# Local and cross attention in one Trainium2 kernel: the values become the stationary operand of the local attention, and reciprocals are taken over a row's heads alone

## The chip, the core and the metric

The kernel is written by hand for one core of a Trainium2 chip: every engine (TensorE or PE, VectorE or DVE, ScalarE or ACT, GpSimd or POOL, SyncE or SP) has its own instruction list, and the lists meet at semaphores. TensorE's weight loads are shown apart, as PEld. The metric is the device time in microseconds of the whole program, median of several runs.

## What is computed

The input is 8 sequences of 512 tokens by 512 channels, float32. First a cross attention to 77 context rows (16 heads of 32), then two layers of local attention (8 heads of 64, window 256) and gated MLP. Cut to what matters here:

```python
# cross attention, per head of 32:  softmax(q k^T / sqrt(32), masked) v
attn = softmax(where(mask, neg_inf, sim)); out = einsum('bhqk,bhkd->bhqd', attn, v)
# local attention, per head of 64 and block of 128 queries (up to 384 keys):
q = l2norm(q) * qs;  k = l2norm(k) * ks;  q, k = rotary_xpos(q, k)
sim = einsum('bhwid,bhwjd->bhwij', q * 8.0, k)
attn = softmax(where(mask, -max, sim));  out = einsum('bhwij,bhwjd->bhwid', attn, v)
x = x + out.reshape(b, n, 512) @ wo
```

## The kernel before

The program runs five blocks one after the other: cross attention, local attention, MLP, local attention, MLP. Each block goes over the 8 sequences, and the work of the next sequence is started inside the present one. A loop body holds two sequences, and the last two stand outside the loop.

**Local attention** (`local_attention_block`). A sequence has 4 query blocks `q` of 128 tokens and 8 heads, so 32 items `i`; an item has 128, 256 or 384 keys (q = 0, 1, and 2 or 3). Every engine walks through steps `t` from 0 to `LAST_STEP` in the same way:

- TensorE computes the scores of items t and t+1 at every even step (`scores`, L863, into two banks `s_bank`). It transposes the probabilities of item t-3 (`transposed_probs`, L869) and multiplies those of item t-5 with the values (`weighted_values`, L883). In that product the transposed probabilities (128 x 128) are the stationary operand and 64 columns of `v` the moving one. A float32 product is issued as two instructions in the trace, each with a weight load, so a block of 128 keys costs two of them; a transpose costs one.
- VectorE adds the mask, copies the scores to `score` and takes the row maximum in one operation (`tops`, L1010), then makes `minus_top` from it with a second, tiny operation on one column (L1013). `score` has two buffers, so `tops` of item i waits for the exponentials of item i-2.
- ScalarE takes the exponentials with their row sums (`exponentials`, L937), 8 heads giving the sums of a block.
- The copy of transposed probabilities out of `t_bank` goes to ScalarE for even items (L943) and to VectorE for odd ones (L1019).
- `finished` (L1024, L1027) takes 8 reciprocals per row and multiplies the block of outputs with them. TensorE then transposes it ("To", L843), ScalarE and VectorE split it in two float32r parts (`oT_hi` L929, `oT_lo` L984), and "o" multiplies it with `wo` by 12 products of 512 columns (L19 to L21). VectorE adds it to `z` (L987).

Between these stands a list of larger pieces, `ORDER`, with the step at which each is issued: "q2" is the q projection of block 2 (12 products of 512 columns), "Tk2" the transposes of its k part (L839), "Th0'" and other names with a prime belong to the next sequence. They share two banks `gen`. GpSimd rotates q and k (`turn`, L778 to L794), of which the last steps are a power (L790) and a scaling (L794); "Tk" waits for them.

**Cross attention** (`cross_attention_block`). 16 items of 4 heads each, 30 steps. Here the values are the stationary operand already (L378, 32 columns per head, the four heads in four column groups of the array). The sums' reciprocals are taken on VectorE over 512 columns, each head's sum being read 32 times (L528), at steps 6, 10, 14 and 18. TensorE transposes them ("Ti", L343), ScalarE copies them, and VectorE scales the output with them (L536).

The MLP blocks are not touched.

## Time and profile before

| what | us |
|---|---|
| median of 3 runs | 3941.79 |
| lowest, highest | 3940.18, 3948.78 |
| profiled execution | 3941.23 |
| its span, first to last instruction | 3939.4 |
| cross attention block, about | 0 to 599 |
| local attention, layers 0 and 1, about | 599 to 1459, 2288 to 3146 |
| MLP, layers 0 and 1, about | 1459 to 2288, 3146 to 3939 |

The profile shows one execution. In the page's groups of instructions "busy" is the union of a group's intervals and "mean" the duration of one. Matmuls overlap in the array, so a duration of one is longer than the time it takes from the engine: what counts is from one start to the next. A bracket at the end of a timeline row is idle time of that engine before the row, with what ended it. A row of busy time by stretch gives the stretch in us, its length, the busy time of PE, PEld, DVE, ACT and POOL with their instructions in brackets, TensorE's granted clock as a share of 2.4 GHz (its lower level is 1.2 GHz, 0.5), and the share of the DMA engines and GB/s.

### The profile page before, as it was taken

How to read it: one execution, taken by the hardware profiler on the slowest of the kernel's cores; microseconds unless marked ns; L12 is line 12 of the kernel's file. 1: busy time of each engine (PE TensorE's matmuls, PEld its weight loads, DVE VectorE, ACT ScalarE, POOL GpSimd, SP SyncE). 2: the span in 40 equal slices, each digit the busy share in tenths (PEclk: the TensorE clock that was granted, in tenths of full speed). 3: DMA queues.
4: the chain of work that ended last, by engine and by line, in shares of the span. 5: the costliest groups of instructions: out<-in, count | busy, mean ns of one | idle time of the engine just before them, and what ended most of it. 6: DMA issues, size and time to landing. Idle time of an engine off the chain costs nothing. (4 is left out here: it accounts for less than half of the span.)

```text
span 3939.4 us, 53652 instructions
## 1 busy us (share of the span) xinstructions
PE 3608.6 (92%) x18464; PEld 2788.8 (71%) x18464; DVE 1864.7 (47%) x4082; ACT 1301.5 (33%) x3076; POOL 863.9 (22%) x753
## 2 busy tenths in 40 slices
PE   7888886999999978999999969999999689999998
PEld 5666665777777756777777757777777577777776
DVE  5676674555555544333233255555555443333332
ACT  3444453444444431111111134444444311111111
POOL 1111104333233325000000043332333250000000
PEclk9999997999999988999999989999999899999999
DMA  2101102000000013000000020000000131111111
GB/s 77 66 34 43 59 33 85 20 23 22 23 22 22 12 44 88 27 28 27 27 27 27 11 84 20 23 22 23 22 22 12 46 86 27 27 27 27 27 31 18
DMA packets 105973, 137.06 MB, mean 35 GB/s; under 512 B 21994, under 2 KB 50650, under 8 KB 105708
## 3 DMA queue, kind: packets, MB, share of 16 engines
q1 hardware_dynamic: 101100, 125.29, 9.7%
q0 software_dynamic: 4608, 8.39, 1.4%
q8 instruction: 147, 2.41, 0.3%
q14 instruction: 118, 0.97, 0.1%
HBM read 83.33 MB, written 50.33 MB: 34 GB/s over the span
## 5 line engine op out<-in xcount | busy, mean ns | idle before, releaser
L19 PE MATMUL up_mlp<-hT_hi_mlp,w_hi_mlp 128*128 128x512 f32 (+1 forms) x1408 | 563.4, 400 | 17.9 <-DVE hT_lo_mlp L1363 11.0
L20 PE MATMUL up_mlp<-hT_lo_mlp,w_hi_mlp 128*128 128x512 f32 (+1 forms) x1408 | 560.9, 398 | 0.0
L21 PE MATMUL up_mlp<-hT_hi_mlp,w_lo_mlp 128*128 128x512 f32 (+1 forms) x1408 | 560.4, 398 | 0.0
L1371 DVE SCALAR_TENSOR_TENSOR u_mlp<-up_mlp,b_col_mlp,gelu_mlp 128x512 f32<-128x512 f32 (+1 forms) x176 | 132.1, 751 | 886.7 <-ACT gelu_mlp L1314 886.7
L1314 ACT ACTIVATE gelu_mlp<-up_mlp,b_col_mlp 128x512 f32<-128x512 f32 (+1 forms) x176 | 120.9, 687 | 1023.7 <-PE up_mlp L21 1023.6
L937 ACT ACTIVATE prob_att<-score_att,minus_top_att,rnorm_att 128x384 f32<-128x384 f32 (+2 forms) x512 | 320.4, 626 | 419.3 <-DVE minus_top_att L1013 408.4
L883 PEld LDWEIGHTS o_bank_att<-v_att,probT_att 128*128 128x128 f32 x2304 | 326.3, 205 | 114.6 <-issue 105.7
L1010 DVE CUSTOM_DVE_ANT_0 score_att<-s_bank_att,mask_att 128x384 f32<-128x384 f32 (+2 forms) x512 | 231.4, 452 | 264.4 <-PE s_bank_att L863 204.2
L883 PE MATMUL o_bank_att<-v_att,probT_att 128*128 128x64 f32 x2304 | 356.0, 287 | 0.1
L19 PE MATMUL gen_att<-w_hi_att,hT_hi_att 128*128 128x512 f32 x768 | 323.1, 421 | 35.8 <-ACT raw_att L922 19.0
L778 POOL TENSOR_TENSOR rot_cos_att<-raw_att,tab_att 128x512 f32<-128x512 f32 x128 | 164.2, 1283 | 850.0 <-ACT raw_att L922 850.0
L19 PEld LDWEIGHTS up_mlp<-hT_hi_mlp,w_hi_mlp 128*128 128x128 f32 (+1 forms) x1408 | 262.4, 186 | 94.7 <-DVE hT_lo_mlp L1363 14.5
L21 PEld LDWEIGHTS up_mlp<-hT_hi_mlp,w_lo_mlp 128*128 128x128 f32 (+1 forms) x1408 | 262.4, 186 | 69.8
L863 PE MATMUL s_bank_att<-kT_att,qT_att 64*128 64x384 f32 (+2 forms) x1024 | 266.7, 498 | 48.1 <-DVE top_att L1010 35.5
L20 PEld LDWEIGHTS up_mlp<-hT_lo_mlp,w_hi_mlp 128*128 128x128 f32 (+1 forms) x1408 | 262.6, 187 | 67.4
L20 PE MATMUL gen_att<-w_lo_att,hT_hi_att 128*128 128x512 f32 x768 | 308.2, 401 | 0.0
L21 PE MATMUL gen_att<-w_hi_att,hT_lo_att 128*128 128x512 f32 x768 | 307.8, 401 | 0.0
L19 PE MATMUL acc_mlp<-w_hi_mlp,u_hi_mlp 128*128 128x512 f32 (+1 forms) x704 | 281.8, 400 | 4.4 <-DVE u_lo_mlp L1375 4.4
L20 PE MATMUL acc_mlp<-w_lo_mlp,u_hi_mlp 128*128 128x512 f32 (+1 forms) x704 | 279.3, 397 | 0.0
L21 PE MATMUL acc_mlp<-w_hi_mlp,u_lo_mlp 128*128 128x512 f32 (+1 forms) x704 | 277.6, 394 | 0.0
L869 PE MATMUL t_bank_att<-ident,prob_att 128*128 128x128 f32 x1152 | 230.1, 293 | 0.0
L863 PEld LDWEIGHTS s_bank_att<-kT_att,qT_att 64*128 64x128 f32 x1024 | 109.3, 202 | 138.4 <-DVE top_att L1010 69.7
(152 smaller groups left out, 6268.5 us busy)
## 6 DMA issues: line engine op xcount, KB each, us to landing
z_att<-z SPq DMA_DIRECT2D x16, 1024.0 KB, 5.6
y<-z_att SPq DMA_DIRECT2D x64, 256.0 KB, 2.0
y_mlp<-y SPq DMA_DIRECT2D x16, 1024.0 KB
w_raw_mlp<-in_L_ffn_w_dram SPq DMA_DIRECT2D x60, 256.0 KB, 3.5
x_cross<-in_x_dram SPq DMA_DIRECT2D x8, 1024.0 KB, 5.8
out_dram<-x_cross SPq DMA_DIRECT2D x32, 256.0 KB, 2.1
z<-z_cross SPq DMA_DIRECT2D x32, 256.0 KB, 2.1
z<-y_mlp SPq DMA_DIRECT2D x32, 256.0 KB, 2.2
```

Of the source, the lines that this page charges most:

```text
L19: pe.matmul(out, lhs_hi, rhs_hi, start=first, stop=False)
L20: pe.matmul(out, lhs_hi, rhs_lo, start=False, stop=False)
L21: return pe.matmul(out, lhs_lo, rhs_hi, start=False, stop=last)
L778: pool.tensor_tensor(rot_cos[:, m, :].rearrange("p (h d) -> p h d", d=DH), raw[:, m, :].rearrange("p (h d) -> p h d", d=DH), tab[:, 2 * m, ...
L863: pe.matmul(s_bank[i % 2][:, 0:N], qT[rows, h // 2, q * P:(q + 1) * P], kT[rows, h // 2, (q + 1) * P - N:(q + 1) * P], start=True, stop=Tr ...
L869: mm = pe.transpose(t_bank[i % 2][:, b * P:(b + 1) * P], prob[:, i % 4, b * P:(b + 1) * P], ident[:, :])
L883: mm = pe.matmul(o_bank[q % 2][:, h * DH:(h + 1) * DH], probT[:, i % 2, b * P:(b + 1) * P], v[:, q + 1 - blocks + b, h * DH:(h + 1) * DH], ...
L937: act.activation(prob[:, i % 4, 0:N], score[:, i % 2, 0:N], ACT.Exp, bias=minus_top[:, i % 4:i % 4 + 1], scale=rnorm[:, q, h:h + 1], accum ...
L1010: dve.tensor_tensor_reduce(score[:, i % 2, 0:N], s_bank[i % 2][:, 0:N], mask[:, KEYS - N:KEYS], 1.0, -3e38, ALU.add, ALU.max, top[:, i % 4 ...
L1314: act.activation(gelu[0:r, :], bank[pair_of(p, place(c, after == 0)) + 1][0:r, :], ACT.Gelu, bias=b1_col[0:r, 1, c:c + 1]).then_inc(gelu_d ...
L1371: dve.scalar_tensor_tensor(out=u[0:r, :], in0=bank[pair_of(p, place(c, last))][0:r, :], scalar=b1_col[0:r, 0, c:c + 1], in1=gelu[0:r, :], ...
```

## The change

In the local attention:

- `weighted_values` handles two heads at once, at even steps (items t-6 and t-5). The values (128 keys x 64 columns) are now stationary and 128 columns of transposed probabilities move. The even head writes partitions 0 to 63 and the odd one 64 to 127 of the same 128 columns, so the output comes out transposed. `probT` has 4 buffers.
- "To" is gone. In its place the reciprocals, 8 per row, are spread to 512 columns by a copy on VectorE (`inverted`), transposed ("Ti"), copied by ScalarE, and multiplied with the output bank (`scaled`). The two-part split then reads SBUF (`split`), at steps 15, 23, 31, 39 on ScalarE and 16, 24, 32, 40 on VectorE.
- The maximum becomes a minimum: the k tables and the mask have their sign turned, and the one VectorE operation also multiplies by `rnorm` (`lows`). Its result is used as it is, and the operation on one column goes away.
- VectorE reads both score banks of a pair at the even step. `score` has 4 buffers, so it waits for the exponentials of item i-4.
- `ORDER` is changed: "o" comes 1 to 3 steps later, and the last one at step 41.

In the cross attention VectorE takes 16 reciprocals per row, and GpSimd spreads them to 512 columns (`spread`).

```diff
+            def spread(n, q):
+
+                pool.wait_ge(reciprocal_done, n * J + (q + 1))
+                wait_alone(pool, consts, oT_done, n * J + (q + 1))
+                pool.tensor_scalar(inverse[:, q % 2, :].rearrange("p (h d) -> p h d", d=DH),
+                                   reciprocal[:, q % 2, :].unsqueeze(2).to_broadcast([P, HEADS, DH]), 1.0, 1.0,
+                                   ALU.mult, ALU.mult).then_inc(inverse_done, 1)
...
-                dve.reciprocal(inverse[:, q % 2, :].rearrange("p (h d) -> p h d", d=DH),
-                               total[:, q % 2, :].unsqueeze(2).to_broadcast([P, HEADS, DH])).then_inc(inverse_done, 1)
+                dve.reciprocal(reciprocal[:, q % 2, :], total[:, q % 2, :]).then_inc(reciprocal_done, 1)
...
-             (11, "Tk2"), (15, "To0"), (17, "o0"), (17, "v3"), (18, "Tq3"), (18, "Tk3"), (22, "To1"),
-             (24, "Th0'"), (24, "o1"), (24, "Th1'"), (24, "Th2'"), (26, "Th3'"), (26, "q0'"), (28, "k0'"),
-             (30, "To2"), (31, "q1'"), (32, "o2"), (33, "Tq0'"), (33, "v0'"), (34, "Tk0'"), (37, "k1'"),
-             (38, "To3"), (38, "v1'"), (40, "o3")]
+             (11, "Tk2"), (12, "Ti0"), (15, "v3"), (18, "Tq3"), (18, "Tk3"), (19, "o0"), (20, "Ti1"),
+             (24, "Th0'"), (25, "Th1'"), (25, "Th2'"), (26, "Th3'"), (26, "q0'"), (27, "o1"), (28, "k0'"),
+             (28, "Ti2"), (31, "q1'"), (33, "Tq0'"), (33, "v0'"), (34, "Tk0'"), (35, "o2"), (36, "Ti3"),
+             (37, "k1'"), (38, "v1'"), (41, "o3")]
...
-                    mm = pe.matmul(o_bank[q % 2][:, h * DH:(h + 1) * DH], probT[:, i % 2, b * P:(b + 1) * P],
-                                   v[:, q + 1 - blocks + b, h * DH:(h + 1) * DH], start=(b == 0), stop=(b == blocks - 1))
+                    for e in range(2):
+                        mm = pe.matmul(o_bank[q % 2][e * DH:(e + 1) * DH, m * P:(m + 1) * P],
+                                       v[:, q + 1 - blocks + b, (2 * m + e) * DH:(2 * m + e + 1) * DH],
+                                       probT[:, (i + e) % 4, b * P:(b + 1) * P], start=(b == 0), stop=(b == blocks - 1))
...
-                dve.tensor_tensor_reduce(score[:, i % 2, 0:N], s_bank[i % 2][:, 0:N], mask[:, KEYS - N:KEYS], 1.0, -3e38,
-                                         ALU.add, ALU.max, top[:, i % 4:i % 4 + 1]).then_inc(top_done, 1)
-                dve.wait_ge(top_done, n * ITEMS + (i + 3))
-                dve.scalar_tensor_tensor(out=minus_top[:, i % 4:i % 4 + 1], in0=top[:, i % 4:i % 4 + 1], scalar=-1.0,
-                                         in1=rnorm[:, q, h:h + 1], op0=ALU.mult, op1=ALU.mult).then_inc(minus_top_done, 1)
+                dve.tensor_tensor_reduce(score[:, i % 4, 0:N], s_bank[i % 2][:, 0:N], mask[:, KEYS - N:KEYS],
+                                         rnorm[:, q, h:h + 1], 3e38, ALU.add, ALU.min, low[:, i % 4:i % 4 + 1])\
+                   .then_inc(low_done, 1)
...
+                dve.reciprocal(reciprocal[:, q % 2, :], total[:, q % 2, :]).then_inc(reciprocal_done, 1)
+                wait_alone(dve, consts, reciprocal_done, n * J + (q + 1))
+                dve.tensor_copy(inverse[:, q % 2, :].rearrange("p (h d) -> p h d", d=DH),
+                                reciprocal[:, q % 2, :].unsqueeze(2).to_broadcast([P, HEADS, DH])).then_inc(inverse_done, 1)
...
+                dve.tensor_tensor(oT[:, q % 2, :], o_bank[q % 2][:, :], inverseT[:, q % 2, :], ALU.mult).then_inc(oT_done, 1)
...
-                    if t < ITEMS:
-                        tops(n, t)
+                    if t < ITEMS and t % 2 == 0:
+                        lows(n, t)
+                        lows(n, t + 1)
```

How the order moves at three places. First TensorE before, in a pair of steps with 384 keys (the second scores of the pair, the product with the values of one item, a transpose set, the "To" transposes of the output, and then the odd step):

```order
L863 MATMUL s_bank_att<-kT_att,qT_att 128x384
L883 MATMUL o_bank_att<-v_att,probT_att 128x64 x3
L869 MATMUL t_bank_att<-ident,prob_att 128x128 x3
L898 REGISTER_ALU
L843 MATMUL gen_att<-ident,o_att 128x128 x4
L883 MATMUL o_bank_att<-v_att,probT_att 128x64 x3
L869 MATMUL t_bank_att<-ident,prob_att 128x128 x3
```

And such a pair now:

```order
L875 MATMUL s_bank_att<-kT_att,qT_att 128x384
L872 REGISTER_ALU
L875 MATMUL s_bank_att<-kT_att,qT_att 128x384
L899 MATMUL o_bank_att<-probT_att,v_att 64x128 x6
L882 MATMUL t_bank_att<-ident,prob_att 128x128 x3
L879 REGISTER_ALU
L882 MATMUL t_bank_att<-ident,prob_att 128x128 x3
```

The six products of a pair stand together behind the scores, and the odd step has transposes alone.

Next VectorE before, in an odd and the following even step with 384 keys (the ISA rows are the fused operation of `tops` or `lows` and the reading of its accumulator):

```order
L1010 ISA score_att,top_att<-s_bank_att,mask_att 128x384
L1010 ISA top_att 128x1
L1012 REGISTER_ALU
L1013 SCALAR_TENSOR_TENSOR minus_top_att<-top_att,rnorm_att 128x1
L1024 RECIPROCAL inverse_att<-total_att 128x8
L1025 REGISTER_ALU
L1027 TENSOR_TENSOR o_att<-o_bank_att,inverse_att 128x512
L1010 ISA score_att,top_att<-s_bank_att,mask_att 128x384
L1010 ISA top_att 128x1
L1013 SCALAR_TENSOR_TENSOR minus_top_att<-top_att,rnorm_att 128x1
L1019 COPY probT_att<-t_bank_att 128x384
```

And now:

```order
L1040 COPY probT_att<-t_bank_att 128x384
L1081 REGISTER_ALU
L1031 REGISTER_ALU
L1033 ISA score_att,low_att<-s_bank_att,mask_att,rnorm_att 128x384
L1033 ISA low_att 128x1
L1033 ISA score_att,low_att<-s_bank_att,mask_att,rnorm_att 128x384
L1033 ISA low_att 128x1
```

The two readings of a pair stand side by side, and nothing on one column comes between them.

Last ScalarE at the end of a sequence, before ("k1'", the high part of block 3's output, "v1'", the next sequence's first exponentials):

```order
L921 ACTIVATE square_att<-gen_att 128x512
L922 ACTIVATE raw_att<-gen_att 128x512
L952 REGISTER_ALU
L929 ACTIVATE oT_hi_att<-gen_att 128x4x128
L952 REGISTER_ALU
L924 ACTIVATE v_att<-gen_att 128x512
L952 REGISTER_ALU
L935 ISA
L937 ACTIVATE prob_att,total_att<-score_att,minus_top_att,rnorm_att 128x128
```

And now:

```order
L940 ACTIVATE square_att<-gen_att 128x512
L941 ACTIVATE raw_att<-gen_att 128x512
L980 REGISTER_ALU
L943 ACTIVATE v_att<-gen_att 128x512
L953 REGISTER_ALU
L954 ACTIVATE oT_hi_att<-oT_att 128x512
L980 REGISTER_ALU
```

The high part of block 3's output, which "o3" needs, now stands behind the copy of "v1'".

## Rows read from the trace of the kernel before

**Rows 1.** Busy time by stretch: cross attention, first local attention.
```profile
0.00:599.00 599.00, 503.68 (x3296) 367.63 (x3296) 395.47 (x650) 265.68 (x787) 82.53 (x134) 0.94 0.15 53
599.00:1459.00 860.00, 787.69 (x4288) 605.69 (x4288) 460.43 (x1252) 379.17 (x932) 306.79 (x234) 0.93 0.08 26
```

**Rows 2.** Timeline, TensorE, local attention: start, us, engine, line, operation.
```profile
1004.39 0.50 PE L869 MATMUL t_bank_att<-ident,prob_att 128*128 128x128 f32 x3
1004.73 0.78 PE L883 MATMUL o_bank_att<-v_att,probT_att 128*128 128x64 f32 x6
1005.35 0.50 PE L869 MATMUL t_bank_att<-ident,prob_att 128*128 128x128 f32 x3
1005.77 1.15 PE L863 MATMUL s_bank_att<-kT_att,qT_att 64*128 64x384 f32 x4
1006.86 0.88 PE L883 MATMUL o_bank_att<-v_att,probT_att 128*128 128x64 f32 x6
1007.57 0.50 PE L869 MATMUL t_bank_att<-ident,prob_att 128*128 128x128 f32 x3
```

**Rows 3.** Timeline, TensorE, cross attention.
```profile
227.42 0.65 PE L378 MATMUL o_bank_cross<-probT_cross,v_cross 77*32 77x128 f32 x16
228.00 0.66 PE L368 MATMUL t_bank_cross<-ident,prob_cross 128*77 128x128 f32 x4
```

**Rows 4.** Waits over the whole span: total us, times, longest.
```profile
PEld s_bank_att L863 <- DVE top_att L1010: 69.7, 70, 2.5
...
PE s_bank_att L863 <- DVE top_att L1010: 35.5, 34, 2.1
...
PE gen_att L839 <- POOL turned_att L794: 27.2, 12, 7.8
```

**Rows 5.** Line L1013 of the local attention: duration ns min/median/max.
```profile
L1013 DVE SCALAR_TENSOR_TENSOR minus_top_att<-top_att,rnorm_att x512: 159/160/1197, 641.9 to 3112.1; 128x1 f32<-128x1 f32 x171
```

**Rows 6.** Timelines of VectorE, GpSimd and TensorE at one long L1013.
```profile
977.79 1.12 DVE L1013 SCALAR_TENSOR_TENSOR minus_top_att<-top_att,rnorm_att 128x1 f32<-128x1 f32 x1
...
977.63 1.27 POOL L784 TENSOR_TENSOR turned_att<-rot_cos_att,rot_sin_att 128x512 f32<-128x512 f32 x1
...
978.40 0.70 PE L863 MATMUL s_bank_att<-kT_att,qT_att 64*128 64x256 f32 x2
981.13 0.79 PE L863 MATMUL s_bank_att<-kT_att,qT_att 64*128 64x256 f32 x2 [2.04 <-DVE top_att L1010]
```

**Rows 7.** Groups by line and form, ScalarE: busy us, mean ns, idle before.
```profile
L937 ACT ACTIVATE prob_att<-score_att,minus_top_att,rnorm_att 128x384 f32<-128x384 f32 x256 | 181.3, 708 | 181.8 <-DVE minus_top_att L1013 176.2 <-PE t_bank_att L869 5.4
...
L943 ACT ACTIVATE probT_att<-t_bank_att 128x384 f32<-128x384 f32 x128 | 62.7, 490 | 67.0 <-PE t_bank_att L869 67.0
```

**Rows 8.** Timelines of ScalarE, VectorE and TensorE at a sequence's end.
```profile
1054.95 0.60 ACT L924 ACTIVATE v_att<-gen_att 128x512 f32<-128x512 f32 x1 [2.65 <-PE gen_att L21]
...
1053.71 0.68 DVE L984 TENSOR_TENSOR oT_lo_att<-gen_att,oT_hi_att 128x512 fp32r<-128x512 f32 x1
...
1054.75 0.39 PE L19 MATMUL gen_att<-w_hi_att,oT_hi_att 128*128 128x512 f32 x1
```

**Rows 9.** Timelines of TensorE and VectorE at two reciprocals of cross attention.
```profile
212.70 0.53 PE L359 MATMUL s_bank_cross<-k_diag_cross,qT_cross 128*128 128x308 f32 x1 [1.48 <-ACT prob_cross L435]
...
217.97 3.34 DVE L528 RECIPROCAL inverse_cross<-total_cross 128x512 f32<-128x512 f32 x1
...
221.91 0.66 PE L314 MATMUL gen_cross<-ident,hn_cross 128*128 128x128 f32 x4 [1.00 <-DVE hT_lo_cross L496]
223.38 0.96 PE L359 MATMUL s_bank_cross<-k_diag_cross,qT_cross 128*128 128x308 f32 x2 [0.81 <-ACT prob_cross L435]
```

**Rows 10.** Timeline, VectorE, local attention: the small reciprocal.
```profile
1006.07 0.20 DVE L1024 RECIPROCAL inverse_att<-total_att 128x8 f32<-128x8 f32 x1
```

**Rows 11.** Busy time by stretch, one sequence: sparse steps, then later ones.
```profile
978.00:989.00 11.00, 8.96 (x41) 6.66 (x41) 8.46 (x24) 5.39 (x17) 7.62 (x6) 0.66 0.00 1
...
999.00:1016.00 17.00, 16.83 (x107) 12.50 (x106) 9.23 (x30) 9.47 (x22) 0.00 (x0) 1.00 0.02 8
```

More of the change, by code:

```diff
@@ L291, in step @@
                     root(n + 1)
+                spread(n, 0)
+                if after:
                     add_bias(n + 1, 1 - p)
+                spread(n, 1)
+                spread(n, 2)
                 for j in range(J):
+                    if j == 1:
+                        spread(n, 3)
                     tile = n * J + j
@@ L661, in local_attention_block @@
         v = sb("v", [P, J, D])
-        score = sb("score", [P, 2, KEYS])
-        top, minus_top = sb("top", [P, 4]), sb("minus_top", [P, 4])
-        prob, probT = sb("prob", [P, 4, KEYS]), sb("probT", [P, 2, KEYS])
-        total, inverse = sb("total", [P, 2, HEADS]), sb("inverse", [P, 2, HEADS])
-        o = sb("o", [P, 2, D])
-        oT_hi, oT_lo = sb("oT_hi", [P, K, S], F32R), sb("oT_lo", [P, K, S], F32R)
+        score = sb("score", [P, 4, KEYS])
+        low = sb("low", [P, 4])
+        prob, probT = sb("prob", [P, 4, KEYS]), sb("probT", [P, 4, KEYS])
+        total, reciprocal, inverse = sb("total", [P, 2, HEADS]), sb("reciprocal", [P, 2, HEADS]), sb("inverse", [P, 2, D])
+        inverseT, oT = sb("inverseT", [P, 2, D]), sb("oT", [P, 2, D])
+        oT_hi, oT_lo = sb("oT_hi", [P, 2, K, P], F32R), sb("oT_lo", [P, 2, K, P], F32R)
         gen, s_bank, t_bank, o_bank = ([ps(f"{x}{i}") for i in range(2)] for x in ("gen", "s_bank", "t_bank", "o_bank"))
@@ L892, in step @@
                         scores(n, t + 1)
[L893 to L894 removed]
+                    if LAG_PV < t <= ITEMS + LAG_PV and t % 2 == 0:
+                        weighted_values(n, t - LAG_PV - 1)
                     if LAG_T <= t < ITEMS + LAG_T:
@@ L901, in _ @@
             pe.sem_inc(t_done, 4)
+            for e in range(2):
+                pe.sem_inc(probT_done[e], 1)
             pe.wait_ge(edge_zero, 2)
@@ L950, in step @@
                         exponentials(n, t)
+                    if t > HEADS and t % HEADS == HEADS - 1:
+                        split(n, t // HEADS - 1)
                     for g, label in groups(t, after):
@@ L1039, in step @@
+                    if t > HEADS and t % HEADS == 6:
+                        scaled(n, t // HEADS - 1, after)
+                    if t > HEADS and t % HEADS == 0:
+                        split(n, t // HEADS - 2)
                     for g, label in groups(t - 1, after):
```

102 lines of the change are left out of this document (52 added, 50 removed).

## Prediction

> **What bounds the kernel now.** I read the busy time by stretch first. In the first local attention TensorE is busy 787.7 of 860 us, VectorE 460.4 and ScalarE 379.2; in the cross attention it is 503.7, 395.5 and 265.7 of 599 [rows 1]. TensorE is the bound in both, with about 72 us of idle time in a local layer and 95 in the cross block, and no other engine comes near. The granted clock is 0.93 and 0.94 there, so some time also runs at 1.2 GHz. I then read TensorE's timeline for what each piece takes from one start to the next, the waits for who holds TensorE up, and VectorE's and ScalarE's rows for why. The MLP blocks have no changed line.
>
> **1. The product with the values, local attention.** Before, a pair of items with 384 keys has twelve of these instructions. Six take 0.62 us up to the next start (1004.73 to 1005.35), and six others 0.71 (1006.86 to 1007.57) [rows 2]: 1.33 us a pair, 0.11 us an instruction, though only 64 columns move. So it is the load of 128 weight columns that sets the pace. In proportion a pair with 256 keys costs 0.89 and one with 128 keys 0.44.
>
> After, 64 columns are loaded and 128 move, in two column groups. No row of the local attention shows that; the cross attention does it with four groups. There sixteen instructions take 0.58 us (227.42 to 228.00) [rows 3]. That contains one change between a part of the array and the whole. The price of such a change stands in [rows 2]: three transposes take 0.34 us up to a product of full width (1004.39 to 1004.73) and 0.42 up to the scores, which use half of the rows (1005.35 to 1005.77), so 0.08, say 0.09. What is left, 0.49, is four rounds of four instructions at 0.12 us. With two groups a round holds two instructions, and I take the same 0.12 for it: 128 columns move in both cases. Six rounds and the new change back to full width for the transposes are 6 x 0.12 + 0.09 = 0.81 us; with 256 keys 0.57, with 128 keys 0.33. The change on the way in, from scores to values, was there before.
>
> A sequence has eight pairs with 384 keys, four with 256 and four with 128: 8 x 0.52 + 4 x 0.32 + 4 x 0.11 = 5.9 us. TensorE has nothing better to do at these places, so it lies on the path: 16 sequences (8, in two layers) give **-94 us**. Bounds: if the two groups don't overlap, twelve instructions still take 12 x 0.11 and the 0.09 is added, +1.4 us a sequence, **+23**. At best a round takes 0.11 us and the half-clock stretches save twice, **-115**.
>
> **2. Waits of the scores for VectorE, local attention.** TensorE's weight loads stand still 69.7 us before the scores because VectorE has not read the bank, and the matmuls 35.5 [rows 4]. One such place: GpSimd's addition runs from 977.63 for 1.27 us, the tiny L1013 beside it takes 1.12 us, and the second scores of the pair start 2.7 us after the first, at 981.13, with 2.04 us idle [rows 6]. The median L1013 is 160 ns and the longest 1197 [rows 5]. After the change the banks of a pair are both read at the even step, a whole pair ahead of their next use, no L1013 follows, and exponentials two items back no longer hold the reading up. What is late next? In a pair with 384 keys and no projection, TensorE needs about 1.1 (scores) + 0.81 + 0.76 (six transposes) = 2.7 us; ScalarE needs 2 x 0.71 + 0.49 = 1.9 us [rows 7] and the readings of the two row sums on top. So ScalarE comes close behind but not before TensorE. I take the middle of the two sums, (69.7 + 35.5) / 2, **-53 us**. Bounds: -20 if ScalarE takes over most of it, -90 if the scores of a pair, which sit in different row halves, then always overlap as well.
>
> **3. The new operations of the output.** "Ti" has four transposes where "To" had four: nothing on TensorE. ScalarE gains a copy of 0.60 us per block, 2.4 us a sequence in some 100, beside TensorE's work. VectorE trades L1013 (32 x 0.16 and the long ones) for a copy of 512 columns per block. No row shows such a copy; it lies between the 0.20 us of the reciprocal of 8 columns [rows 10] and the 0.68 of a subtraction of 512 [rows 8], and I take it nearer to the second. Both are four steps and more ahead of the "Ti" or "o" that uses them, so I cost them at 0. The copy may stand behind a GpSimd operation as L1013 does [rows 6], at most 1.3 us each, on VectorE alone; if the lead were gone, it would be 64 x 1.3 = +83 us. Here a page bears on it: the Trainium skill, "SBUF — State Buffer", Who interferes with whom, says that a VectorE copy inside SBUF can take the port pair that it shares with GpSimd for a whole instruction, either one blocking the other. By that rule the copy pays this wait, or GpSimd does, wherever the two meet; the sum would change only where the four-step lead is used up. No row of before has such a copy.
>
> **4. The end of a sequence.** "o3" is now the first TensorE work behind "v1'", and the high part it needs stands behind the copy of "v1'" on ScalarE. Before, "o3" started at 1054.75 right behind "v1'", and ScalarE's copy of "v1'" ran from 1054.95 for 0.60 us [rows 8]. After, that copy (to 1055.55), the high part (0.60, taken as this copy) and the low part on VectorE (0.68 [rows 8]) come first: 1056.85, a new stall of 2.1 us on TensorE in each sequence but the last of a layer. "Tk1" behind it used to wait for GpSimd: 27.2 us in all, 7.8 of them at once [rows 4], so about 1.3 us in each of the others; that wait shrinks as "o3" comes later. Net 1.2 us x 16 = **+19 us**, bounds +8 (the wait of "Tk1" swallows more) and +30 (it swallows nothing).
>
> **5. The reciprocal, cross attention.** L528 occupies VectorE for 3.34 us, and TensorE then idles 1.00 and 0.81 us at the second one of a sequence, 1.48 at the first [rows 9]. The third and fourth lie beside projections. About 3.5 us a sequence, x 8 = 28; the half-clock stretch that such a pause leaves adds a little: **-34 us**. The spreading goes to GpSimd, busy 82.5 of 599 us [rows 1], whose 512-column addition takes 1.27 us [rows 6]; 0.2 + 1.3 is still less than 3.34 and the "Ti" is four steps on. In its list it stands once behind four additions of the bias, some 5 us, against four steps of about 2 us. Bounds: -12 (a second wait takes over) and -55.
>
> **6. The clock.** In the sparse steps of a sequence (978 to 989) it was 0.66, later 1.00 [rows 11]. Less waiting there should shorten them, but the products become shorter too. I take **-8 us**, bounds -60 and +60.
>
> **Sum.** -94 - 53 + 0 + 19 - 34 - 8 = -170. The profiled execution is 3941.2 us (span 3939.4), within 0.6 us of the median, so the forecast is **3771 us**.
>
> **Rivals.**
> - **A, the forecast** (3715 to 3830), with parts 1, 2 and 5 as priced: 0.62.
> - **B, TensorE's saving becomes waiting** (3830 to 3915). ScalarE's 1.9 us and more against TensorE's 2.7 leaves little room; squares, copies of projections and "Ti" come on top in some pairs. If half of part 1 and all of part 2 turn into waits for ScalarE, the sum is -47 + 19 - 34 - 8 = -70, 3871. For it speaks that ScalarE already idles 176.2 us for L1013 in the long items [rows 7], so its order is tight; against it, that it is busy only 379 of 860 us. 0.17.
> - **C, the column groups don't overlap.** Then the change doesn't do what it is for: +23 - 53 + 19 - 34 - 8 = -53, 3888. Against it stands [rows 3]. 0.04.
> - **D, the clock takes it back (slower).** Place: the sparse steps 10 to 18 and the pairs without projections behind them. If with transposes and short products alone TensorE is granted 1.2 GHz there and stays at it until the next projection, some 40 us of a sequence run at half clock instead of 15 (a granted 0.93 [rows 1] is 14% of 107 us). Of the 25 us more, half is lost, 12.5 us: 16 x 12.5 = 200, which is more than the 170 saved, 3971. It decides from 21 us more at half clock a sequence. The Trainium skill, "TensorE: Matmul & The Clock Gate", Part 4, says that transposes don't count as busy for the clock in the way other matmuls do; by that rule this rival gains weight, since transposes become a larger share. Against it: 999 to 1016 has transposes and 64-column products in plenty at 1.00 [rows 11]. 0.06.
> - **E, more than forecast** (below 3715): all upper bounds of 1 and 2 and no sparse half-clock stretch. 0.08.
> - The rest, 0.03, ends within 0.2%.
>
> **How the numbers follow.** A and B hold 0.79, and with C the range reaches 3895 at its upper end; at the lower end 3700 takes in part of E. Range 3700 to 3895. A measurement of this kernel can tell about 0.2%, 8 us, from no change: faster 0.91 (A, B, C, E), same 0.03, slower 0.06.
>
> **What would show it.** In the profile of the changed kernel: rounds of the product at 0.11 to 0.12 us, so some 0.8 us from the first of a pair's twelve instructions to the transposes (wrong: above 1.2); waits of the scores for VectorE below 20 us in all; a new wait of about 2 us before "o3", once a sequence; no VectorE instruction over 1.5 us in the cross block, and a cross block some 34 us shorter; a local sequence of about 95 us instead of 104; a granted clock of 0.9 and more in the local layers. If ScalarE is what ends TensorE's waits there, B is right; if the clock is below 0.85, D.

## The result and the profile after

The changed kernel takes 3758.0 us, median of 4 runs (3756.4 to 3762.0), beside 3942.0 (3940.2 to 3948.8): ratio 0.9531, interval 0.9516 to 0.9546, so 184 us less, where 170 were forecast. Below, an experiment's time is its ratio x 3942, since each has its own runs of the kernel before beside it; a difference of two such times is uncertain by some 10 us. The profiled execution took 3756.4 us (span 3754.6).

Busy time by stretch of the kernel before, cut at each block's first product or transpose (columns as in the table's explanation ahead: cross, local 0, MLP 0, local 1, MLP 1):

```profile
8.60:604.90 596.30, 503.64 (x3297) 367.59 (x3297) 394.56 (x649) 264.40 (x786) 79.76 (x126) 0.94 0.15 53
604.90:1475.50 870.60, 787.69 (x4288) 605.65 (x4288) 465.36 (x1267) 379.17 (x932) 308.70 (x234) 0.92 0.08 27
1475.50:2280.00 804.50, 769.84 (x3297) 607.68 (x3297) 269.30 (x450) 136.69 (x211) 66.87 (x61) 0.97 0.11 36
2280.00:3147.90 867.90, 783.59 (x4288) 603.41 (x4288) 464.74 (x1267) 383.31 (x935) 308.76 (x234) 0.92 0.09 27
3147.90:3939.40 791.50, 763.82 (x3296) 604.35 (x3296) 269.87 (x450) 136.69 (x211) 95.99 (x88) 0.98 0.15 34
```

And after, in the same manner:

```profile
8.50:579.30 570.80, 496.48 (x3296) 362.97 (x3297) 303.19 (x650) 263.26 (x786) 99.22 (x158) 0.95 0.16 56
579.30:1369.80 790.50, 704.35 (x4288) 510.54 (x4289) 425.55 (x1043) 364.94 (x964) 315.28 (x234) 0.96 0.09 30
1369.80:2164.70 794.90, 764.66 (x3297) 604.41 (x3297) 269.96 (x450) 136.72 (x211) 66.84 (x61) 0.98 0.11 36
2164.70:2958.80 794.10, 706.18 (x4289) 513.27 (x4289) 425.25 (x1043) 368.92 (x967) 315.31 (x234) 0.95 0.10 30
2958.80:3754.60 795.80, 765.43 (x3296) 604.87 (x3296) 269.78 (x450) 136.72 (x211) 94.87 (x88) 0.98 0.15 35
```

The local layers give 80.1 and 73.8 us, the cross block 25.5, and of the two MLP blocks, in which nothing was changed, the first gives 9.6 and the second loses 4.3: 184.7 in all. By the clock's records the first MLP block ran 43 us at half clock before and 30 after, the second 30 and 35, which makes some 6 of the 9.6 and 2 of the 4.3; the rest is not explained. In a local layer TensorE's busy time falls by 83 and 77 us, and its idle time stays (82.9 and 84.3 us before, 86.2 and 87.9 after). Its granted clock rises from 0.92 to 0.96 and 0.95.

**The product.** TensorE's timeline after, in two pairs of steps with 384 keys, answers to [rows 2]:

```profile
944.91 0.92 PE L875 MATMUL s_bank_att<-kT_att,qT_att 64*128 64x384 f32 x4
945.75 0.88 PE L899 MATMUL o_bank_att<-probT_att,v_att 128*64 128x128 f32 x12
946.56 0.87 PE L882 MATMUL t_bank_att<-ident,prob_att 128*128 128x128 f32 x6
947.37 0.92 PE L875 MATMUL s_bank_att<-kT_att,qT_att 64*128 64x384 f32 x4
948.21 0.88 PE L899 MATMUL o_bank_att<-probT_att,v_att 128*64 128x128 f32 x12
```

From 945.75 to 946.56 twelve products take 0.81 us, to the digit what was forecast. The four score instructions take 0.84 us up to the product (944.91 to 945.75, 1.09 in [rows 2]), since the two scores of a pair, in different halves of the rows, now nearly always run side by side: at full clock 111 of 128 such pairs take 0.84 us, where 44 of 112 did before.

**The waits**, in us over the whole span, times, longest:

```profile
PE gen_att L19 <- DVE oT_lo_att L1060: 40.1, 16, 3.1
...
PEld s_bank_att L875 <- DVE low_att L1033: 29.5, 36, 1.7
...
PE s_bank_att L875 <- DVE low_att L1033: 22.3, 16, 1.4
...
PE gen_att L852 <- POOL turned_att L807: 16.7, 6, 7.8
```

The scores' waits for VectorE fall from 69.7 and 35.5 us to 29.5 and 22.3 (the forecast wanted them below 20 in all), "Tk1" waits 16.7 for GpSimd instead of 27.2 [rows 4], and a wait of 40.1 us stands before "o3", once a sequence (before, only the last sequence of each layer had it, 3.1 us together). One of these, by timelines of ScalarE, VectorE, GpSimd and TensorE (it answers to [rows 8]):

```profile
987.92 0.60 ACT L943 ACTIVATE v_att<-gen_att 128x512 f32<-128x512 f32 x1 [1.62 <-PE gen_att L21]
988.42 0.62 ACT L954 ACTIVATE oT_hi_att<-oT_att 128x512 fp32r<-128x512 f32 x1
...
989.07 1.18 DVE L1060 TENSOR_TENSOR oT_lo_att<-oT_att,oT_hi_att 128x512 fp32r<-128x512 f32 x1 [0.78 <-ACT oT_hi_att L954]
...
988.44 1.26 POOL L797 TENSOR_TENSOR turned_att<-rot_cos_att,rot_sin_att 128x512 f32<-128x512 f32 x1 [0.76 <-DVE rot_sin_att L1024]
...
990.30 0.80 PE L19 MATMUL gen_att<-w_hi_att,oT_hi_att 128*128 128x512 f32 x1 [2.42 <-DVE oT_lo_att L1060]
```

The high part stands behind the copy of "v1'", as forecast, and the low part needs 1.18 us where 0.68 were expected, because it starts beside GpSimd's operation.

**ScalarE and VectorE** by line and form, with busy us, mean ns and idle time:

```profile
L963 ACT ACTIVATE prob_att<-score_att,low_att 128x384 f32<-128x384 f32 x256 | 158.0, 617 | 184.4 <-DVE low_att L1033 180.2 <-PE t_bank_att L882 2.1
...
L1033 DVE CUSTOM_DVE_ANT_0 score_att<-s_bank_att,mask_att,rnorm_att 128x384 f32<-128x384 f32 x256 | 147.9, 614 | 86.4 <-PE s_bank_att L875 86.2
```

An exponential of 384 columns takes 617 ns where it took 708 [rows 7], which the forecast had not seen. VectorE's reading costs 614 ns with the row's factor in it; in the kernel before the same form took 551:

```profile
L1010 DVE CUSTOM_DVE_ANT_0 score_att<-s_bank_att,mask_att 128x384 f32<-128x384 f32 x256 | 141.2, 551 | 80.5 <-PE s_bank_att L863 69.4 <-ACT prob_att L937 7.2 <-PE gen_att L839 2.6
```

**The clock in the sparse steps**, the place that answers to 978 to 989 in [rows 11], where it was 0.66:

```profile
925.00:936.00 11.00, 9.57 (x63) 6.47 (x64) 7.45 (x20) 6.37 (x21) 8.18 (x6) 1.00 0.01 1
...
928.42 1.10 PE L875 MATMUL s_bank_att<-kT_att,qT_att 64*128 64x256 f32 x4 [1.43 <-DVE low_att L1033]
```

**Where TensorE's time went.** This sum of our own adds up TensorE's time over both local layers, from start to start, by what it was doing; waits over 150 ns are put, in full, to the piece that waited. Work in stretches granted 1.2 GHz counts half in its piece, and the other half is the last row but one. The sum ends at a layer's last product, so it leaves out the pause of some 22 us that follows there in each layer, and lies 46 us below the stretches above. Some of its figures can be off by 2 us.

| us, both local layers | before | fused_min | split_max | after | v3_early |
|---|---|---|---|---|---|
| product with the values | 250 | 252 | 163 | 165 | 165 |
| scores and their waits | 270 | 212 | 296 | 214 | 184 |
| transposes of probabilities | 131 | 133 | 143 | 144 | 148 |
| "o" and its wait | 186 | 187 | 229 | 236 | 201 |
| projections, other transposes, waits | 753 | 743 | 772 | 736 | 715 |
| lost to half clock | 102 | 44 | 90 | 43 | 18 |
| sum | 1692 | 1571 | 1693 | 1538 | 1431 |

(Work at half clock is twice its row: 205 us before, 86 after. With all pauses it is 271 and 151, a fall of the same size.) The columns between are experiments, and the two in the middle hold the point of this case: each has one half of the change.

### The profile page after: what moved, and what is told of

The parts are those of the page before. It is cut to its first block and busy times, and to the rows that moved or that the text cites. A ratio compares the mean times of both kernels' runs of the same rounds, so it can differ in the third digit from the quotient of the medians.

```text
span 3754.6 us, 54174 instructions
## 1 busy us (share of the span) xinstructions
PE 3437.1 (92%) x18464; PEld 2596.1 (69%) x18464; DVE 1694.3 (45%) x3634; ACT 1271.9 (34%) x3140; POOL 895.3 (24%) x785
## 5 line engine op out<-in xcount | busy, mean ns | idle before, releaser
L1033 DVE CUSTOM_DVE_ANT_0 score_att<-s_bank_att,mask_att,rnorm_att 128x384 f32<-128x384 f32 (+2 forms) x512 | 247.6, 514 | 300.5 <-PE s_bank_att L875 269.7
L963 ACT ACTIVATE prob_att<-score_att,low_att 128x384 f32<-128x384 f32 (+2 forms) x512 | 273.6, 535 | 318.6 <-DVE low_att L1033 267.9
L875 PE MATMUL s_bank_att<-kT_att,qT_att 64*128 64x384 f32 (+2 forms) x1024 | 206.3, 455 | 26.0 <-DVE low_att L1033 22.3
L882 PE MATMUL t_bank_att<-ident,prob_att 128*128 128x128 f32 x1152 | 201.6, 287 | 0.0
L899 PEld LDWEIGHTS o_bank_att<-probT_att,v_att 128*64 128x64 f32 x2304 | 120.6, 136 | 111.3 <-issue 84.5
L19 PEld LDWEIGHTS gen_att<-w_hi_att,hT_hi_att 128*128 128x128 f32 x768 | 151.2, 197 | 62.3 <-ACT qT_att L946 21.3
L803 POOL TENSOR_TENSOR rnorm_att<-sumsq_att,minus_half 128x16 f32<-128x16 f32 x64 | 187.1, 2923 | 5.3
```

The lines of the kernel that those rows point to most:

```text
L19: pe.matmul(out, lhs_hi, rhs_hi, start=first, stop=False)
L803: pool.tensor_tensor(rnorm[:, j, :], sumsq[:, j % 2, :], minus_half[:, :], ALU.pow).then_inc(rnorm_done, 1)
L875: pe.matmul(s_bank[i % 2][:, 0:N], qT[rows, h // 2, q * P:(q + 1) * P], kT[rows, h // 2, (q + 1) * P - N:(q + 1) * P], start=True, stop=Tr ...
L882: mm = pe.transpose(t_bank[i % 2][:, b * P:(b + 1) * P], prob[:, i % 4, b * P:(b + 1) * P], ident[:, :])
L899: mm = pe.matmul(o_bank[q % 2][e * DH:(e + 1) * DH, m * P:(m + 1) * P], v[:, q + 1 - blocks + b, (2 * m + e) * DH:(2 * m + e + 1) * DH], p ...
L963: act.activation(prob[:, i % 4, 0:N], score[:, i % 4, 0:N], ACT.Exp, bias=low[:, i % 4:i % 4 + 1], scale=-1.0, accum_out=total[:, q % 2, h ...
```

## The experiments

**fused_min: part 2 alone, on the kernel before.** With 4 score buffers, low for top and minus_top, and the signs turned.

```diff
-                dve.tensor_tensor_reduce(score[:, i % 2, 0:N], s_bank..., mask..., 1.0, -3e38, ALU.add, ALU.max, top...)
-                dve.scalar_tensor_tensor(out=minus_top..., in0=top..., scalar=-1.0, in1=rnorm[:, q, h:h + 1], ...)
+                dve.tensor_tensor_reduce(score[:, i % 4, 0:N], s_bank..., mask..., rnorm[:, q, h:h + 1], 3e38, ALU.add, ALU.min, low...)
...
-                    if t < ITEMS:
-                        tops(n, t)
+                    if t < ITEMS and t % 2 == 0:
+                        lows(n, t)
+                        lows(n, t + 1)
```

> Before with part 2 alone: signs turned, the minimum with rnorm in one VectorE operation, no operation on one column, both banks of a pair read at the even step, 4 score buffers. Product with the values, transposes of the output and ORDER as before. Theory 1 (the stall of 2.06 us between the two scores of a pair in the sparse steps is what leaves TensorE at half clock there): the scores' time and idle time fall by about 56 us in the two layers, and the half-clock time of the local layers falls from some 200 us to under 120, worth another 40: 3942 - 96 = 3846. Theory 2 (the list ORDER, with v3 and o0 in other places, or the shorter products are what keeps the clock up): half-clock time stays near 200 us, 3942 - 56 = 3886.

Measured: 0.9661 (0.9639 to 0.9684), 3808, so -134 us. The table has the parts: scores -58, half clock -58.

**split_max: the changed kernel without part 2.** The edit of fused_min the other way round, in the changed kernel.

> The changed kernel without part 2: maximum and the operation on one column as before, a reading at each step, 2 score buffers; the new product, the new output operations and ORDER stay. Theory 1 (part 2 brings the clock too): waits of the scores for VectorE come back (over 80 us in all) and with them half-clock time in the sparse steps, 3758 + 96 = 3854. Theory 2 (the clock hangs on ORDER and the product): 3758 + 56 = 3814, half-clock time of the local layers about 86 us as now.

Measured: 0.9914 (0.9893 to 0.9934), 3908. That is 151 us behind the changed kernel, where theory 1 had 96, and only 34 ahead of the kernel before, of which the cross block holds 25 to 31. Its first local layer:

```profile
577.50:1440.80 863.30, 753.88 (x4288) 530.21 (x4288) 489.72 (x1299) 391.76 (x964) 316.48 (x234) 0.94 0.08 27
```

The product takes 163 us instead of 250 in the table, but the two layers take 863 and 877 us instead of 871 and 868. So the new product with its new way out gives nearly nothing without part 2: the 87 us come back as waits of the scores (+26), the wait before "o3" (+43), the transposes (+12) and projections (+19). Of these the wait before "o3" is not due to the missing part 2, since the changed kernel has it as well; the waits of the scores are. And half clock stays at 90 of 102 us.

**serial_groups: the product's loops exchanged.**

```diff
-                for b in range(blocks):
-                    for e in range(2):
+                for e in range(2):
+                    for b in range(blocks):
                         mm = pe.matmul(o_bank[q % 2][e * DH:(e + 1) * DH, ...
```

> The changed kernel with the product's two loops exchanged: all blocks of the even head, then all of the odd one, so that instructions that follow each other go to the same column group. The same instructions, columns and data. Theory (the gain of the product is that two instructions in different column groups run side by side, one round of two in 0.12 us): twelve instructions in a row take 12 x 0.11 + 0.09 = 1.4 us for a pair with 384 keys where they take 0.81 now; 8 x 0.6 + 4 x 0.35 + 4 x 0.15 = 6.8 us a sequence, 3758 + 109 = 3867, a little less where ScalarE or VectorE gave the pace. Rival (the shorter weight load of 64 columns is the gain): twelve instructions still take 0.8 to 1.0 us, 3758 to 3790.

Measured: 0.9628 (0.9608 to 0.9648), 3795, +38, between the two. TensorE's timeline:

```profile
952.52 1.15 PE L899 MATMUL o_bank_att<-probT_att,v_att 128*64 128x128 f32 x12
953.60 0.55 PE L882 MATMUL t_bank_att<-ident,prob_att 128*128 128x128 f32 x3
```

Twelve in a row take 1.08 us: not the 1.4 of the theory, and not 0.81. In the changed kernel the two products of a round start 6 to 7 ns apart and a round follows the other after 0.109 us. The single starts in serial_groups read as two chains of six: within each the second instruction comes 0.160 us after the first and the others 0.109 us apart, and the second chain starts 0.275 us after the first instead of 0.006. So the exchange of the loops did not take the overlap away. It delayed the odd head by 0.27 us, which is the whole difference between 1.08 and 0.81; in pairs with 256 and 128 keys the time is unchanged (0.60 beside 0.59, and 0.37). Nor does the lighter load show a gain of its own: with 64 weight columns and 128 moving ones an instruction of one chain takes 0.109 us, with 128 and 64 before it took 0.112. By these starts the gain of the product is the running side by side, and the rival (the shorter load) has no support; a kernel in which the two groups don't overlap at all was not run.

**step_reads, tiny_back, two_buffers: which piece of part 2 counts?** Each undoes one piece in the changed kernel.

```diff
 step_reads
-                    if t < ITEMS and t % 2 == 0:
+                    if t < ITEMS:
                         lows(n, t)
-                        lows(n, t + 1)
 tiny_back
+                dve.wait_ge(low_done, n * ITEMS + (i + 3))
+                dve.scalar_tensor_tensor(out=low2..., in0=low..., scalar=1.0, in1=low..., op0=ALU.mult, op1=ALU.max)
 two_buffers
-        score = sb("score", [P, 4, KEYS])
+        score = sb("score", [P, 2, KEYS])
```

> The changed kernel with one thing undone: VectorE reads one bank of scores at each step, as before, not both in the even step. The minimum with rnorm, 4 score buffers and the missing operation on one column stay. Between split_max (3913) and the changed kernel (3758) lie 155 us. Theory 1 (the tiny operation beside GpSimd is what held the reading up): 3758 + 20 = 3778, waits of the scores for VectorE under 80 us in all. Theory 2 (the reading of the second bank stood behind a copy and the exponentials' buffers, so the pair order is the gain): 3758 + 100 = 3858, half-clock time of the local layers over 150 us.

> The changed kernel with an operation on one column per item put back on VectorE behind each reading (it copies the minimum, and the exponentials wait for it), 512 in all; everything else as changed. Theory 1 (this operation, 0.16 us alone and about 1.05 beside a GpSimd operation, is what held the reading up): 3758 + 100 = 3858. Theory 2 (pair order and buffers are the gain): the reading of the second bank is 0.2 to 0.3 us later in each pair, 256 x 0.1 to 0.25 = 26 to 64 at most where TensorE waits for it, 3758 + 30 = 3788.

> The changed kernel with 2 score buffers instead of 4; both banks of a pair are still read in the even step, and nothing on one column follows. The reading at step t then waits for the exponentials of items t-2 and t-1. Theory 1 (the order on VectorE is nearly all of part 2): 3758 + 10 = 3768. Theory 2 (the buffers let VectorE run ahead of ScalarE; without them the first reading waits for the exponentials of item t-1, which ScalarE finishes some 0.5 to 1 us into the pair): 3758 + 60 = 3818.

Measured: step_reads 0.9888 (0.9873 to 0.9903), 3898, +141; tiny_back 0.9736 (0.9721 to 0.9751), 3838, +81; two_buffers 0.9518 (0.9492 to 0.9543), 3752, no difference to the changed kernel. Undoing the order costs nearly all of part 2's 151 us, undoing the tiny operation's removal about half, so the two are not added: either one makes TensorE wait. With split_max the four cases stand side by side: neither 3908, the tiny operation gone alone 3898, the order alone 3838, both 3757. (split_max also has 2 buffers, which make no difference in the changed kernel.) So the removal gives 10 us, no more than the uncertainty, without the order and 81 with it. Why the order counts so much is seen in the sparse steps of step_reads, VectorE, GpSimd and TensorE:

```profile
950.11 0.48 DVE L1033 CUSTOM_DVE_ANT_0 score_att<-s_bank_att,mask_att,rnorm_att 128x256 f32<-128x256 f32 x1 [1.50 <-PE s_bank_att L875]
...
950.56 0.29 DVE L1040 COPY probT_att<-t_bank_att 128x128 f32<-128x128 f32 x1
950.77 0.68 DVE L1021 TENSOR_REDUCE sumsq_att<-square_att 128x8 f32<-128x512 f32 x1
951.36 1.40 DVE L1023 TENSOR_TENSOR rot_sin_att<-raw_att,tab_att 128x256 f32<-128x256 f32 x1
952.68 1.48 DVE L1024 TENSOR_TENSOR rot_sin_att<-raw_att,tab_att 128x256 f32<-128x256 f32 x1
954.08 0.47 DVE L1033 CUSTOM_DVE_ANT_0 score_att<-s_bank_att,mask_att,rnorm_att 128x256 f32<-128x256 f32 x1
...
951.21 1.26 POOL L797 TENSOR_TENSOR turned_att<-rot_cos_att,rot_sin_att 128x512 f32<-128x512 f32 x1
952.43 1.44 POOL L791 TENSOR_TENSOR rot_cos_att<-raw_att,tab_att 128x512 f32<-128x512 f32 x1
...
951.11 0.70 PE L875 MATMUL s_bank_att<-kT_att,qT_att 64*128 64x256 f32 x2
954.62 0.82 PE L875 MATMUL s_bank_att<-kT_att,qT_att 64*128 64x256 f32 x2 [2.81 <-DVE low_att L1033]
```

The odd reading of the pair (954.08) has its scores in the bank since about 949.9, but stands in VectorE's list behind a copy, the row sums and the two sines of a projection. These two take 1.40 and 1.48 us instead of 0.41, since they start beside GpSimd's operations. TensorE has issued one score of the next pair (951.11) and waits 2.81 us for the bank of the other. Read in the even step, both banks are free before that work begins. Its first local layer and the same steps by stretch:

```profile
578.60:1445.80 867.20, 760.68 (x4288) 537.95 (x4288) 434.37 (x1043) 372.83 (x964) 315.20 (x233) 0.92 0.08 27
951.00:962.00 11.00, 8.19 (x36) 5.49 (x35) 6.15 (x14) 4.44 (x15) 8.30 (x7) 0.69 0.01 1
```

The clock there is 0.69, as in the kernel before (0.66), and 1.00 in the changed one, where the wait at this place is 1.43 us (the row above of 928.42).

**pair_alone: the order alone, on the kernel before.**

```diff
-                    if t < ITEMS:
+                    if t < ITEMS and t % 2 == 0:
                         tops(n, t)
+                        tops(n, t + 1)
```

> Before with one thing changed: VectorE reads both banks of a pair in the even step. Maximum, operation on one column and 2 score buffers stay, and the product too. Theory 1 (the odd reading behind the copies, sums and sines is what TensorE waited for, as step_reads showed from the other side): over half of fused_min's 134 us, 3942 - 80 = 3862, half-clock time of the local layers under 140 us. Theory 2 (the order helps only together with 4 buffers and without the tiny operation, since with 2 buffers the readings wait for the exponentials and the tiny operations hold up the second reading): within 20 us of 3942.

Measured: 0.9862 (0.9836 to 0.9887), 3888, -54, between the two theories, with 177 us at half clock, so theory 1's second number missed. The order alone gives less than half of fused_min's 134 us, here as in the changed kernel (split_max to tiny_back, 70 of 151); the rest needs the tiny operation away as well: of its 512, 121 take over 0.5 us, beside GpSimd's operations (95 in the kernel before).

**cross_only: part 5 alone, on the kernel before.** The whole cross block of the changed kernel, and nothing else.

> Before with the change of the cross attention alone (16 reciprocals per row on VectorE, the spread on GpSimd). Theory (the blocks don't influence each other, and the 25.5 us by which the cross block is shorter after the change are this part): ratio 0.9935, 3916 beside 3942. Rival (part of that gain or of the local one comes from code or placement elsewhere): under 15 us or over 40.

Measured: 0.9922 (0.9907 to 0.9936), 3911, -31 (25 to 37). In its profile the cross block takes 570.2 us, as in the changed kernel (570.8). The rows of the changed kernel, duration min/median/max:

```profile
L542 DVE RECIPROCAL reciprocal_cross<-total_cross x32: 219/244/254, 67.0 to 556.0; 128x16 f32<-128x16 f32 x32
...
L286 POOL TENSOR_SCALAR inverse_cross<-reciprocal_cross x32: 607/617/642, 67.5 to 557.0; 128x512 f32<-128x512 f32 x32
```

GpSimd spreads in 0.62 us, less than the 1.27 that were assumed for it.

**scale_ptr: the exponentials' scale from a column in SBUF.**

```diff
-                               scale=-1.0, accum_out=total[:, q % 2, h:h + 1]).then_inc(prob_done, 1)
+                               scale=minus_one[:, 0:1], accum_out=total[:, q % 2, h:h + 1]).then_inc(prob_done, 1)
```

> The changed kernel with the exponentials' scale read from a column of SBUF that holds -1, instead of the constant -1.0; nothing else differs. After the change an exponential of 384 columns takes 617 ns where it took 708, of 256 columns 504 for 596, of 128 columns 400 for 491. Theory (the scale operand is the difference of 91 ns): 708, 596 and 491 ns come back, 512 x 91 = 47 us of ScalarE, most of it hidden behind TensorE, 3758 + 10 = 3768. Rival (the second per-row operand costs nothing, the input or its place does): 617 ns, 3758.

```profile
L964 ACT ACTIVATE prob_att<-score_att,low_att,minus_one_att 128x384 f32<-128x384 f32 x256 | 181.1, 707 | 173.9 <-DVE low_att L1035 171.2 <-PE t_bank_att L883 1.9
```

The duration is back at 707 ns, so the operand is the difference. The time is 0.9522 (0.9495 to 0.9548), the same as without: 47 us of ScalarE lie beside TensorE's work.

**tail_early and tail_early_tk: the end of a sequence.**

```diff
 tail_early: ScalarE, VectorE
-                    if t > HEADS and t % HEADS == HEADS - 1:
-                        split(n, t // HEADS - 1)
+                    if t in (15, 23, 31, 37):
+                        split(n, (15, 23, 31, 37).index(t))
...
-                    if t > HEADS and t % HEADS == 0:
-                        split(n, t // HEADS - 2)
+                    if t in (16, 24, 32, 38):
+                        split(n, (16, 24, 32, 38).index(t))
 tail_early_tk, on top
-    ORDER = [(0, "Tq1"), (0, "Tk1"), (1, "q2"), (3, "v2"), ...
+    ORDER = [(0, "Tq1"), (1, "q2"), (1, "Tk1"), (3, "v2"), ...
```

> The changed kernel with the two-part split of block 3's output at steps 37 (ScalarE) and 38 (VectorE) instead of 39 and 40, so ahead of the copies of k1' and v1'. Theory (the wait of 2.42 us before o3 is the order on ScalarE and VectorE alone): the wait before o3 goes in 14 sequences, but Tk1 of the next sequence then meets GpSimd's rotation, which ends 1.5 us later than TensorE would come; 0.9 us a sequence and some of the half-clock stretch that follows the pause remain as gain: 3758 - 13 = 3745 (3728 to 3752). Rival (nothing behind it is late): 3758 - 34 = 3724. Rival (the wait for GpSimd swallows all): 3758.

> tail_early with Tk1 moved from step 0 to step 1, behind q2, so that TensorE has 12 products to do while GpSimd finishes the rotation. In tail_early the wait before o3 fell from 46 us to 12 in the local layers, and the wait of the transposes for GpSimd rose from 17 to 53: the pause only moved. Theory: with q2 in between that wait falls below 15 us, 3750 - 38, and with less half-clock time behind the pause 3750 - 45 = 3705 (3695 to 3720). Rival (the copies of q2 and of Tk1 now meet on ScalarE or the scores of block 1 come late): 3735 or more.

Measured: tail_early 0.9500 (0.9484 to 0.9515), 3745, -12; tail_early_tk 0.9362 (0.9348 to 0.9375), 3690, -67. In the first the waits before "o" fall from 46 to 12 us by the sum above, and this one has grown from 16.7:

```profile
PE gen_att L852 <- POOL turned_att L807: 52.8, 16, 7.7
```

In the second it is 10.0, two waits at a layer's start:

```profile
PE gen_att L852 <- POOL turned_att L807: 10.0, 2, 5.0
```

**v3_early: a projection over the last regular wait.**

```diff
-             (11, "Tk2"), (12, "Ti0"), (15, "v3"), (18, "Tq3"), ...
+             (11, "v3"), (11, "Tk2"), (12, "Ti0"), (18, "Tq3"), ...
```

> tail_early_tk with the projection v3 at step 11, ahead of Tk2, instead of step 15. In every sequence TensorE still waits 1.43 us before the scores of step 12, because VectorE does the sums and sines of k3 first (L1021 to L1024, 3 us beside GpSimd), and there is no projection between. Theory: 2.8 us of v3 cover that wait, nothing else is late: 16 x 1.4 = 22, and the half-clock stretch behind it in two or three sequences, 3693 - 25 = 3668. Rival (steps 13 to 18, now without a projection, wait in the same way for ScalarE or VectorE): 3685 or more.

Measured: 0.9251 (0.9231 to 0.9271), 3647, -43 to tail_early_tk and -110 to the changed kernel: the fastest of all. Its first local layer:

```profile
577.20:1314.60 737.40, 689.41 (x4288) 502.43 (x4288) 418.31 (x1042) 366.13 (x964) 313.52 (x233) 0.97 0.10 32
```

## Why the prediction was right

Forecast 3771 (3700 to 3895), measured 3758: the case A, and its time. But the sum came out through errors that cancel. What the profiles show, in the order of the table: product -85, scores -56, transposes of probabilities +13, "o" +50, projections and the rest -17, half clock -59, then the cross block -25.5 and the MLP blocks -5, which is -185 in all.

- **Part 1, -94.** Right as a price: 250 to 165 us, -85 at full clock, and 0.81 us for a pair. The price came from the rows of the cross attention; the reason given beside it, that the load of 128 weight columns sets the pace, is not borne out, as the starts in serial_groups show (0.109 us with 64). Two things were missed. The change to full width costs more than 0.09 us: by the trace's single starts the first transpose comes 0.203 us after the last product, and the second 0.165 after the first instead of 0.11, which is 13 us in the row of the transposes. And "it lies on the path" was too simple. The new product with its new way out (parts 1, 3 and 4) is worth 3 us without part 2 (split_max beside cross_only) and 20 with it (3808 - 31 - 3757), each uncertain by some 10. In the profiles' sum it is nothing without part 2 and 33 us with it: most of the product's 87 goes into "o" and its wait (+43 and +49) in both cases, and without part 2 another 26 go into waits of the scores. With the end of a sequence repaired the step from fused_min is 87 (tail_early_tk), but that holds a gain at "Tk1" that is not the product's, and the repair was not tried without part 2.
- **Part 2, -53.** The waits are right: -56 in the scores' row. As a part it is worth 134 us alone and 151 beside the others. Of its causes the forecast named three at once and leaned on the long L1013 of [rows 6] and the missing lead on ScalarE; the runs show that the place of the odd reading in VectorE's list counts first, that the tiny operation adds to it only once that place is right (3908 to 3898 without, 3838 to 3757 with it), and that the exponentials two items back (the buffers) don't count in the changed kernel.
- **Part 3, 0.** The copy takes 0.43 us alone, between the bounds of 0.20 and 0.68, and 1.45 in 14 of 64. No engine waited for the copy.
- **Part 4, +19.** The mechanism and the place are right, the size is at the upper bound of 30 or just over it: 40.1 us of waits, of which 3.1 were there before, and 6 of short waits before other "o"s, less 10.5 at "Tk1", is +32. The wait of one sequence is 2.42 us for 2.1, with L1060's 1.18 us for 0.68 in it (14 of its 64 take over 1 us). tail_early shows the swallowing that was forecast: repaired, the pause goes to "Tk1".
- **Part 5, -34.** -25.5 in the profile, -31 (25 to 37) in cross_only. In the sequences no VectorE operation is longer than 0.77 us (two splits of weights of 2.29 us stand at the block's start), and there is no new wait. The term that was too large is the waits: TensorE's idle time in the block fell by 18 us (92.7 to 74.3) where 28 were forecast, since the scores still wait 42.9 us for the exponentials (55.9 before). Time at half clock fell from 78 to 61 us, which is worth 8 and was allowed for with 6.
- **Part 6, -8: the step that failed.** Time at half clock fell by 119 us, which gives back about 60, the bound. The forecast set the products' shortening against the shorter waits and so took -8. The runs show no such load: fused_min has the fall (205 to 89 us) with the old product, and split_max keeps 181 us with the new one. So the term belonged to part 2, with 58 us in the table. The half-clock stretches that went are those that followed the wait of 2 us amid the sparse steps; that this wait brought them is read from their place, and no run changes the wait alone.
- **Rivals.** B (waiting for ScalarE) is not what came, though its thought, that TensorE's saving turns into waiting, is exactly split_max, with VectorE in ScalarE's place. C is refuted by the starts of the changed kernel itself, two 6 to 7 ns apart. D: its sparse steps, full of transposes, have a clock of 1.00 (925 to 936), so the rule from the Trainium skill, "TensorE: Matmul & The Clock Gate", Part 4, that was weighed there does not decide here.
- **The signs.** Hit: 0.81 us for the twelve products, the wait before "o3", a local sequence of some 93 us (95 forecast), a clock of 0.96 and 0.95. Missed: the scores' waits for VectorE (29.5 and 22.3 us, not below 20), the cross block (25.5 us shorter, not 34), and two VectorE instructions over 1.5 us in it.

## What to carry to other kernels

An in-order engine that frees another's buffers should do that first: look at what stands in its list between the moment the data is there and the instruction that frees them, and move the freeing ahead of all that is not waited for. Price a shorter instruction on the bound engine only together with the waits beside it, because the gain of one and of the other are not added: the new product takes 87 us less of TensorE's time, and the kernel got 3 us of that before VectorE's reading was mended and 20 after, the rest going into waits, most of them before "o3". And a pause that is moved by a better order goes to the next late engine; it is gone only when independent work stands in its place, as q2 and v3 did here for another 98 us.

## What the runs showed of the hardware

In this kernel a VectorE operation between SBUF operands that starts beside GpSimd's additions and products of 512 columns waits for their end. The changed kernel's copy of 512 columns, duration min/median/max, and one long case with the GpSimd operation beside it:

```profile
L1047 DVE COPY inverse_att<-reciprocal_att x64: 427/428/1445, 640.2 to 2925.8; 128x512 f32<-128x512 f32 x64
...
976.88 1.45 DVE L1047 COPY inverse_att<-reciprocal_att 128x512 f32<-128x512 f32 x1
...
976.77 1.27 POOL L797 TENSOR_TENSOR turned_att<-rot_cos_att,rot_sin_att 128x512 f32<-128x512 f32 x1 [0.43 <-DVE rot_sin_att L1024]
```

All 14 long copies start beside L797 and end 0.28 us after it; 16 others run beside the power L803 (16 columns, 2.92 us) in the usual 0.43. This is what the Trainium skill, "SBUF — State Buffer", Who interferes with whom, describes as a lock held for a whole instruction, and the trace agrees for L797; L803 shows that not every long GpSimd operation holds it.

A second per-row operand costs ScalarE's exponential 91 ns (617 to 707 in scale_ptr). VectorE's fused operation takes 63 ns more with one (551 to 614), but there the maximum also became a minimum, and no run separates the two. For ScalarE the Trainium skill, "ScalarE: Activation LUTs", What ACT_TABLE_LOAD costs, gives about 93 ns for each such operand, and scale_ptr agrees.

Two column groups of TensorE run side by side even when the program lists all six instructions of one head before those of the other: in serial_groups the second chain starts 0.275 us after the first, each going on at 0.109 us. A change from half of the columns back to full width costs here 0.09 us at the first transpose (0.203 us behind the last product, where a product's own spacing is 0.109) and 0.05 at the second (0.165 for 0.109).

TensorE's clock fell behind a wait of 2.0 us amid transposes and short products in all eight sequences of the first local layer before, and in none but one behind 1.43 us at the same place after. Behind the 2.42 us before "o3", amid projections, it fell in some sequences only.
